# Weight quantization spread otherwise over two stages, and a small eviction moved from ScalarE to VectorE

## The diff under test

The pooling stage pumps one piece and not two at its first place in a tile (four in a tile). The attention stage pumps three pieces in a step and not two. The four evictions of the pooled entries (8x512 each, scaled by a column) are done by VectorE's `tensor_scalar` instead of ScalarE's `activation`.

```diff
@@ pooling stage, tile i
         if i >= 10:
-            pump_quant(2)
+            pump_quant(1)
         t_ew = Sc.op("scalar", lambda e: e.activation(
@@ for q4 in range(4):
-            te = Sc.op("scalar", lambda e, q4=q4, b=bnk: e.activation(
-                sb_entsc[:, q4 * 512:(q4 + 1) * 512], b.t[0:8, 0:512], AF.Identity,
-                scale=sb_stat[0:8, 23:24]),
+            te = Sc.op("vector", lambda e, q4=q4, b=bnk: e.tensor_scalar(
+                sb_entsc[:, q4 * 512:(q4 + 1) * 512], b.t[0:8, 0:512],
+                sb_stat[0:8, 23:24], None, ALU.mult),
                 waits=bnk.rd_waits() + [t_rc] + (ent_dmas[-2:] if q4 == 0 else []))
@@ attention stage, each of 9 steps of a head
             gen_next = run_gen(gen_next)
-            pump_quant(2)
+            pump_quant(3)
```

## The program it belongs to

```python
# layer 0: attention block, then feed-forward block, both between layernorms
x = x + _layernorm(attn(_layernorm(x)))
x = x + _layernorm(ffn(_layernorm(x)))
...
# attention: R = 16 tokens are pooled to one entry, by a softmax of h @ Wc
w = softmax((h @ Wc + bc).reshape(B, C, R), axis=-1)
entries = einsum('bcr,bcrh->bch', w, h.reshape(B, C, R, HID))
...
# feed-forward: each weight is replaced by sign * group scale, or by 0
def ternary_quant(w_fp32, g=64):
    w = w_fp32.astype(bfloat16); w_g = w.reshape(-1, g)
    scale = clip(mean(abs(w_g), axis=-1, keepdims=True), 1e-08, None)
    q = clip(round(w_g / scale), -1, 1)
    ...
gate, up = split(x @ ternary_quant(w_gate_up).T, 2, axis=-1)
out = rms_norm(silu(gate) * up) @ ternary_quant(w_proj).T
```

## The kernel as it stood

| quantity | before |
|---|---|
| time, median of 2 runs | 10811.93 us (10811.56 to 10812.31) |
| time of the profiled execution | 10792.02 us |
| span of its slowest core | 10790.2 us |
| TensorE matmul busy | 3860.2 us (36%) |
| VectorE busy | 2787.7 us (26%) |
| ScalarE busy | 2013.9 us (19%) |
| first to last start of a piece's transposed load | 1565.8 to 7460.3 us |
| granted TensorE clock, 1800 to 2200 us (pooling) | 1.00 |
| granted TensorE clock, 5000 to 5300 us (attention) | 0.55 |

### Profiler output for the unedited kernel

The page is one execution under the profiler, slowest core; times in us unless marked ns, Lnnn a source line. Parts: engine busy times, 40 slices in busy tenths (PEclk is TensorE's granted clock), DMA queues, the critical chain, the costliest instruction groups (busy, mean ns, idle before and its releaser), DMA issues.

```text
span 10790.2 us, 57524 instructions; the slowest of 8 cores (10744.4 to 10790.2 us)
## 1 busy us (share of the span) xinstructions
PE 3860.2 (36%) x13190; PEld 1300.0 (12%) x13190; DVE 2787.7 (26%) x5348; ACT 2013.9 (19%) x3545; POOL 265.0 (2%) x409
## 2 busy tenths in 40 slices
PE   0000012222433333333333333333331775567652
PEld 0000000000101101110101011101110332223221
DVE  0000134444333343333333333343004000000002
ACT  0000144444122222222222222222002000000000
POOL 0000000000000000000000000000000000000000
PEclk9999999999655555555555555555665997789876
DMA  9999722222111111111111111111113544345434
GB/s 102 111 110 109 106 66 72 72 75 76 26 35 38 37 34 35 37 34 38 40 35 38 35 35 36 36 32 31 30 28 103 104 103 87 71 97 109 97 70 130
DMA packets 1226675, 691.21 MB, mean 64 GB/s; under 512 B 1085805, under 2 KB 1185526, under 8 KB 1210358
## 3 DMA queue, kind: packets, MB, share of 16 engines
q0 software_dynamic: 39776, 236.85, 14.6%
q10 hardware_dynamic: 1000448, 302.06, 13.6%
q1 hardware_dynamic: 186134, 148.62, 4.7%
HBM read 586.59 MB, written 270.53 MB: 79 GB/s over the span
## 4 chain that ended last, share of the span: by engine, by line
PE 27%; DMA 23%; DVE 16%; ACT 12%; another core or an unknown queue 11%; issue 10%; ACTq 1%; DVEq 1%; SPq 0%
DMA sb_wt<-wbf_gu 7%; DMA sb_wsl<-whatT_gu 6%; PE pbA L1123 5%; PE pbA L1169 5%; PE pbA L695 4%; DMA sb_wt<-wbf_p 4%; DMA ffnsc<-sb_mtmp 3%; ACT sb_shs L366 3%; PE ptrf L370 3%; DVE sb_rsqb L739 2%; PE pbA L1023 2%; DMA aosc<-sb_mtmp 1%; PE pmisc L362 1%; ACT sb_shf L375 1%
## 5 line engine op out<-in xcount | busy, mean ns | idle before, releaser
L362 PE MATMUL pmisc<-sb_absq,sb_I 128*2 128x512 bf16 x768 | 449.9, 586 | 1766.8 <-DVE sb_absq L354 1766.8
L366 ACT ACTIVATE sb_shs<-pmisc 2x512 bf16<-2x512 f32 x768 | 450.9, 587 | 2427.9 <-PE pmisc L362 2422.9
L370 PE MATMUL ptrf<-sb_shs,sb_E 2*128 2x512 bf16 x768 | 445.9, 581 | 638.7 <-ACT sb_shs L366 638.7
L354 DVE TENSOR_SCALAR sb_absq<-sb_wt 128x1024 uint16<-128x1024 uint16 x384 | 163.8, 426 | 1941.0 <-DMA sb_wt<-wbf_gu 1227.0
L1123 PE MATMUL pbA<-sb_xn2T,sb_wsl 128*128 128x512 bf16 x2048 | 556.2, 434 | 281.1 <-DMA sb_wsl<-whatT_gu 281.1
L375 ACT ACTIVATE sb_shf<-ptrf 128x512 bf16<-128x512 f32 x768 | 459.6, 598 | 631.6 <-PE ptrf L370 631.6
L498 PE MATMUL ptrb<-sb_idbf,sb_xnbf 128*128 128x128 bf16 x144 | 38.0, 264 | 1364.1 <-ACT sb_xnbf L450 1284.8
L1169 PE MATMUL pbA<-sb_hh,sb_wsl 128*128 128x512 bf16 x2048 | 511.1, 416 | 25.9 <-DMA sb_wsl<-whatT_p 23.2
L695 PE MATMUL pbA<-sb_xnT,sb_wsl 128*128 128x512 bf16 (+1 forms) x2048 | 477.5, 395 | 91.2 <-ACT sb_qf L703 50.1
L398 DVE SCALAR_TENSOR_TENSOR sb_what<-sb_mq,sb_absq 128x1024 bf16<-128x1024 bf16 x384 | 470.8, 1226 | 69.3 <-DVE sb_absq L394 68.9
L1133 PE MATMUL pbB<-sb_xn2T,sb_wsl 128*128 128x512 bf16 x2048 | 462.9, 379 | 0.0
(11 more groups left out here) (187 smaller groups left out, 4353.9 us busy)
## 6 DMA issues: line engine op xcount, KB each, us to landing
sb_wsl<-whatT_gu ACTq DMA_DIRECT2D x256, 512.0 KB, 6.3
wbf_gu<-Wgu POOLq DMA_DIRECT2D x4, 16384.0 KB, 304.8
whatT_gu<-sb_what POOLq DMA_DIRECT2D x256, 256.0 KB, 2.4
wbf_p<-Wp POOLq DMA_DIRECT2D x4, 8192.0 KB, 267.1
sb_xc<-xb SPq DMA_DIRECT2D x32, 1024.0 KB, 5.6
whatT_p<-sb_what POOLq DMA_DIRECT2D x128, 256.0 KB, 3.6
sb_xc<-xo SPq DMA_DIRECT2D x17, 1024.0 KB, 10.4
wbf_q<-Wq POOLq DMA_DIRECT2D x1, 8192.0 KB, 228.8
```

The source lines that it names most:

```text
L362: tm = Sc.op("tensor", lambda e, fs=fs, sl=sl: e.matmul(bkMS.t[0:2, 0:512], sb_I2[:], sb_absq[:, sl, fs:fs + 512], start=True, stop=True), ...
L366: tse = Sc.op("scalar", lambda e, ssl=ssl: e.activation(sb_shs[:, ssl, :], bkMS.t[0:2, 0:512], AF.Identity), waits=bkMS.rd_waits() + gsrin ...
L370: tex = Sc.op("tensor", lambda e, ssl=ssl: e.matmul(bkTF.t[:, 0:512], sb_E2[:], sb_shs[:, ssl, :], start=True, stop=True), waits=bkTF.wr_w ...
```

## Forecast, written ahead of the run

The prediction took serial chains, with no engine full, as the bound. Pooling's -192 and -55 us and attention's +229 us sum to -18 us: 10,790 us, between 10,670 and 10,930 us, with 0.81 for within 2%.

## Timing with the edit

The edit hardly moved the run time (+0.22%).

The kernel became slightly slower: 10831.40 us (median of 35 runs, 10799.41 to 10881.33) beside 10808.59 us (34 runs of the kernel before); the ratio is 1.0022, 95% interval 1.0011 to 1.0032, by which it is about 24 us slower.

A forecast was written before the change was run, and what follows sets the result against it.

The forecast's parts named there:

- a serial chain hand over hand: Pooling and attention: no engine is full; weight quantization passes from load through TensorE and ScalarE rounds to the next load.
- One piece fewer in each pooling tile, -192 us: Pooling: 4 pieces instead of 5 in each of 22 tiles, at 8.74 us a piece, takes 192 us away.
- The eviction on VectorE lets the next load start earlier, -55 us: Pooling: ScalarE issues the next load while VectorE evicts, saving up to 2.48 us in each of 22 tiles, 55 us.
- 38 emptied steps give back 592 us: Attention: 38 steps lose both pieces, a pair costing 15.57 us, which gives back 592 us.
- The danger that was named: Attention: next head's projections and rotations already cover half the pair; 296 us back, about 11,090 us; slower by over 2%: 0.10.
- 99 steps get a third piece at 8.29 us each, 821 us: Attention: 99 steps get a third piece, priced at 8.29 us from one load-to-load stretch, adding 821 us.
- the forecast's +229 us for attention: Attention: third pieces add 821 us and emptied steps give back 592 us, a sum of +229 us.
- The work is moved, and a piece costs about the same in both places: Pooling and attention: pieces are moved and not removed, at about equal cost, so -18 us in all, no change.
- The clock, left in the range: TensorE's granted clock might rise in steps without pieces and fall in steps with three; no size given.

## Review

### Why the prediction was wrong

The forecast was 10,790 us, no change with a slight gain of 18 us. The time lies inside the range that was given, but the kernel became 24 us slower (ratio 1.0022, interval 1.0011 to 1.0032). The main cause is bunching: attention takes its pieces three to a step for 98 steps, two in the next one, and none in the last 45. With nothing else changed, three pieces a step instead of two made the kernel 103 us slower (attention +98.8 us with the same 274 pieces). Within the change, the same 296 pieces spread two to a step cost attention +178.9 us, and bunched +267.1 us: 88 us for the bunching, more than the eviction's move gave (-61.4 us in pooling when done alone).

Point by point:

- That the stages where the change acts are a serial chain hand over hand, and no engine full, was right. After the change VectorE is busy 27% of the span and ScalarE 18%, and in attention the loads of a step stand 8.4 us apart in the chain of waits.
- "One piece fewer in each pooling tile, -192 us": right, a little large. With the pumps alone changed, pooling lost 179.8 us, 8.2 us for each of 22 pieces.
- "The eviction on VectorE lets the next load start earlier, -55 us": right, a little small. Alone it took 61.4 us out of pooling, although the nine tiles without pieces each became 0.7 us longer (15.8 to 16.5 us), as VectorE's eviction lasts 729 to 739 ns and ScalarE's 665 to 680 ns. That the two pooling terms together, -247 us, nearly meet the measured -245.5 us is luck: they missed in opposite directions.
- "38 emptied steps give back 592 us": right. By the spans of the steps on core 1, before against after, they gave back 584 us. The danger that was named, that the next head's projections and rotations already cover half of a pair, did not come true.
- "99 steps get a third piece at 8.29 us each, 821 us": this is the step that failed, by its size. The count is one too high: 296 pieces at three a step leave two for the 99th step, so 98 steps get a third piece, and the price that was taken makes 812 us of them and a gain of 27 us of the whole sum. They cost 848 us, by the spans on core 1 of the 11 heads that got them, 8.7 us each. A third piece cost 8.4 us among the gate-up weights (a head of 9 steps went from 303.6 to 379 us), close to the estimate, and 9.0 us among the down-projection's (307.1 to 388.5 us). The estimate came from one stretch among the down-projection's weights whose load took 3.04 us; that is near the shortest of its kind, as the loads of attention show on core 1 of the kernel before:

```profile
L350 ACTq DMA_TRANSPOSE sb_wt<-wbf_p x128: 1159/1184/1814, 5320.5 to 7460.3; - x128
...
DMA to landing us min/median/max: 3.0/3.9/5.3
...
L350 ACTq DMA_TRANSPOSE sb_wt<-wbf_gu x146: 1160/1246/1787, 2860.2 to 5301.3; - x146
...
DMA to landing us min/median/max: 2.9/3.3/5.6
```

- The 27 us by which 848 us exceed 821 us and the 8 us missing from the emptied steps are nearly the whole gap between the forecast's +229 us for attention and the +266 us measured on that core, and turn a gain of 18 us into a loss.
- "The work is moved, and a piece costs about the same in both places": right as to the place, and wrong in what it left out. Spread nearly two to a step, the 22 pieces cost attention 179 us, as much as the 180 us that they took from pooling. But the sum itself held a loss that the text did not name: the two pieces of an emptied step cost 15.1 to 15.6 us, and two third pieces 16.8 to 18. With one piece a step in four heads, the first piece in a step cost 6.8 us, and each further one 8.3 to 8.4 us (gate-up weights). By the chains of waits, only the last piece of a step has its TensorE and ScalarE rounds hidden, under VectorE's work on the piece before it and on the next chunk's scores. Each emptied step gives that overlap up.
- The clock, left in the range, played no part that shows: 0.55 before and 0.54 after at 5000 to 5300 us. At 6900 to 7400 us, where the pieces are gone after the change, it was 0.59 for 0.55, and a step without pieces takes 8.4 us in both kernels.

What stays open: why a further piece of the down-projection's weights costs 9.0 us and not 8.4. Its load stands in the chain and takes 3.9 us for 3.3 at the median, which is about that difference; but no run isolated it, and why the load takes longer is not shown.

### What to carry to other kernels

When background work is slotted between the steps of a serial chain, ask what the first, the second and the third piece in a step cost: filling some steps and emptying others loses the overlap that each step offers once, and here the same pieces spread almost evenly turned 0.2% slower into 0.7% faster. When large terms of opposite sign sum to nearly zero, take each unit price from several stretches and from each kind of work, since 0.4 us in a piece (8.7 for 8.29) decided the sign here. A small eviction can be worth moving off a queue that also issues loads, even to an engine on which it lasts longer (0.73 us on VectorE for 0.67 us on ScalarE, and 61 us gained in the stage).

### What the runs showed of the hardware

The granted clock did not tell the time of a lone matmul. In pooling the profile grants 1.00 (the 2.4 GHz level), in attention 0.55 (mostly the 1.2 GHz level), and the quantization's 512-column matmul (L362) lasts 0.60 us in the chain of both, with a median of 586 ns in both stretches. The feed-forward stage's 512-column matmuls (L1123) have a median of 379 ns, at a granted 0.87.

For 512 columns and weights of 128x128, the formulas of the Trainium skill's page "TensorE: Matmul & The Clock Gate", section "Single matmul latency", give an estimate of 609 ns at 1.2 GHz and 379 ns at 2.4 GHz; the feed-forward matmuls agree with the second, though they run in a stream, and the pooling stage's 0.60 us (with weights of 128x2) stands near the first, although the granted clock there reads 1.00. No run here shows why.
